# Interleaving the first expert units with the last router stage of an attention-plus-experts block

**Profiler page.** The page is one execution under the profiler, slowest core; times in us unless marked ns, Lnnn a source line. Parts: engine busy times, 40 slices in busy tenths (PEclk is TensorE's granted clock), DMA queues, the critical chain, the costliest instruction groups (busy, mean ns, idle before and its releaser), DMA issues.

```text
span 248.4 us, 7380 instructions
## 1 busy us (share of the span) xinstructions
PE 211.4 (85%) x2827; PEld 136.1 (55%) x2828; DVE 146.5 (59%) x534; ACT 180.3 (73%) x257; POOL 113.0 (45%) x192
## 2 busy tenths in 40 slices
PE   7895976784999999999599999999989649999970
PEld 2483662342543534442256567667756438999960
DVE  6988987802668395320013865755462556899960
ACT  2669746994698999999589989899999623344420
POOL 8700680663411414157356653262353200778783
PEclk9999795897799999999689999999999955999995
DMA  5400064445971243434212231233231051343342
GB/s 157 131 1 0 3 154 124 103 107 131 226 239 46 55 100 91 103 94 136 74 47 82 65 110 56 76 110 108 67 109 30 11 150 57 91 54 33 32 36 20
DMA packets 24925, 21.26 MB, mean 86 GB/s; under 512 B 3486, under 2 KB 20399, under 8 KB 24884
## 3 DMA queue, kind: packets, MB, share of 16 engines
q1 hardware_dynamic: 21812, 18.17, 27.6%
q0 software_dynamic: 3072, 2.54, 6.6%
HBM read 8.13 MB, written 5.34 MB: 54 GB/s over the span
## 4 chain that ended last, share of the span: by engine, by line
PE 60%; DVE 17%; ACT 12%; issue 7%; POOLq 1%; POOL 1%; ACTq 0%; DVEq 0%
PE psV L1443 22%; PE psS L1411 11%; ACT pbuf L713 9%; PE psS L1536 7%; PE psS L1591 3%; PE psM L1591 3%; PE psM L1477 2%; PE psM L1482 2%; DVE bst L761 2%; PE psM L1487 2%; PE psM L1457 2%; PE psS L1292 1%; DVE stack L789 1%; ACT xn L617 1%; PE psM L1304 1%
## 5 line engine op out<-in xcount | busy, mean ns | idle before, releaser
L713 ACT ACTIVATE pbuf<-psS 128x1024 f32<-128x1024 f32 x144 | 135.4, 1065 | 15.8 <-PE psS L1411 10.6
L572 POOL TENSOR_SCALAR_AFFINE_SELECT pbuf<-pbuf 128x256 f32<-128x256 f32 x128 | 53.2, 436 | 85.7 <-ACT pbuf L713 85.1
L1443 PE MATMUL psV<-pbuf,vz 128*18 128x128 f32 (+1 forms) x1760 | 79.9, 317 | 0.9 <-DVE ots L1003 0.9
L1443 PEld LDWEIGHTS psV<-pbuf,vz 128*18 128x18 f32 x1760 | 46.1, 100 | 26.3 <-issue 17.4
L1411 PE MATMUL psS<-stack 64*128 64x256 bf16 (+3 forms) x480 | 50.0, 306 | 9.3 <-issue 6.4
L1411 PEld LDWEIGHTS psS<-stack 64*128 64x128 bf16 x480 | 17.4, 96 | 37.5 <-issue 17.8
L595 POOL DMA_INDIRECT out<-sq,back x16 | 24.9, 1556 | 6.7 <-issue 3.0
L733 ACT ACTIVATE qkn<-psS,b1c 128x128 f32<-128x128 f32 x32 | 10.0, 363 | 17.0 <-PE psS L1536 16.9
L1003 DVE COPY ots<-psV 128x512 f32<-128x512 f32 x8 | 5.5, 689 | 26.3 <-PE psV L1443 26.3
L1536 PE MATMUL psS<-xeT,stack 128*128 128x128 f32 x128 | 19.0, 296 | 0.0
L558 POOL DMA_INDIRECT dispatched<-h,slot x14 | 13.8, 984 | 9.4 <-DVE slot L1126 5.7
(11 more groups left out here) (210 smaller groups left out, 281.1 us busy)
## 6 DMA issues: line engine op xcount, KB each, us to landing
stack<-parts SPq DMA_DIRECT2D x88, 64.0 KB, 2.1
stack<-in_L_ffn_w SPq DMA_DIRECT2D x32, 128.0 KB
dispatched<-zeros SPq DMA_DIRECT2D x8, 132.0 KB, 2.7
dispatched_last<-zeros SPq DMA_DIRECT2D x8, 132.0 KB, 2.5
xe<-dispatched SPq DMA_DIRECT2D x4, 264.0 KB, 4.0
xt<-in_L_attn_x SPq DMA_DIRECT2D x2, 512.0 KB, 3.8
stack<-spare SPq DMA_DIRECT2D x4, 256.0 KB, 6.6
out<-xt SPq DMA_DIRECT2D x3, 256.0 KB, 2.6
```

What stands on the lines that cost most here:

```text
L572: ins = nc.gpsimd.affine_select(out=v, in_=v, compare_op=ALU.is_ge, fill=0.0, base=0, pattern=[[0, 2], [1, P]], channel_multiplier=-1)
L713: nc.scalar.activation(pbuf[n % NPB][:, :, :], psS[n % NPS][:, :, :], ACT.Exp).then_inc(s_exp, 1)
L1443: ins = T_.matmul(psV[r0:r0 + 2 * VW, c[0] * P:(c[0] + len(c)) * P], vz[:, b * NT + j, p // 4, p % 2 * 2 + g, z:z + 2 * VW], src[:, at[0]: ...
```

**Starting point.**

| what | value |
|---|---|
| time, median of three runs | 250.81 us |
| the profiled execution's own time / its span | 250.26 / 248.4 us |
| TensorE busy | 211.4 us (85%) |
| ScalarE busy | 180.3 us (73%) |
| VectorE busy | 146.5 us (59%) |
| GpSimd busy | 113.0 us (45%) |
| chain that ended last, by engine | PE 60%, DVE 17%, ACT 12%, issue 7% |

**Computes.**

```python
h = layernorm(x) * (1 + ca) + sa                 # x: (2, 1024, 128), mod rows from silu(c) @ wmod
x = x + ga * attention(h)                        # 16 heads of 8, causal, layernormed q and k
h = layernorm(x) * (1 + cb) + sb
# experts: 2048 tokens, top-1 of 8, capacity 256 each, in order of tokens
pos = cumsum(onehot) * onehot - 1
expert_inputs = einsum('gtd,gtec->gecd', h, dispatch)
y = relu(expert_inputs @ w1 + b1) @ w2 + b2      # w1: 128x512, w2: 512x128 for each expert
x = x + gb * combine(y, gate)
```

**Patch.** The steps of stages two and three (counted from nought) stand at other units; the fourth stage's last step moves from unit 138 to 130, and its two scatters to units 133 and 134. In the last round the units that hold a masked block come first. On VectorE and TensorE, the first two expert units (and a third transpose) are placed between the last router stage's steps, and their rectification is VectorE's alone. The ring of output and factor buffers grows from four to eight. At the boundary between the two halves, unit 7 is finished ahead of the numbering and the transpose of unit 8. GpSimd waits for the last stage's plain write to the output only at the second half.

```diff
-        return units
+        return units if i < NT - 2 else sorted(units, key=lambda unit: not any(j == t for _, j, t in unit))
...
-          (90, 1, "turn_h"), (92, 1, "logits"), (96, 2, "turn"), (98, 2, "project"), (100, 1, "counts"),
-          (102, 2, "rstd"), (106, 2, "centre"), (108, 2, "modulate"), (110, 2, "turn_h"), (112, 2, "logits"),
-          (118, 3, "turn"), (120, 3, "project"), (122, 2, "counts"), (124, 3, "rstd"), (126, 3, "centre"),
-          (127, 3, "modulate"), (128, 3, "turn_h"), (130, 3, "logits"), (138, 3, "counts")]
+          (90, 1, "turn_h"), (92, 1, "logits"), (96, 2, "turn"), (98, 2, "project"), (99, 2, "rstd"),
+          (100, 1, "counts"), (102, 2, "centre"), (104, 2, "modulate"), (106, 2, "turn_h"), (108, 2, "logits"),
+          (114, 2, "counts"), (118, 3, "turn"), (120, 3, "project"), (121, 3, "rstd"), (122, 3, "centre"),
+          (123, 3, "modulate"), (124, 3, "turn_h"), (126, 3, "logits"), (130, 3, "counts")]
...
-    ROUTER_EXP = {n + 6: stage for n, stage, step in AT if step == "logits"}
-    SCATTERS = {n: 1 for n in (62, 63, 64, 65, 108, 109, 110, 111, 130, 131, 132, 133)}
+    ROUTER_EXP = {n + (6 if stage < 2 else 3): stage for n, stage, step in AT if step == "logits"}
+    SCATTERS = {n: 1 for n in (62, 63, 64, 65, 108, 109, 110, 111, 120, 121, 122, 123, 133, 134)}
...
-    NY = 4
+    NY = 8
+    EARLY = 2
...
-            pool.wait_ge(f_o, 16 * STAGES)
+            pool.wait_ge(f_o, 16 * (STAGES - 1))
             for n, (half, e) in enumerate(UNITS):
+                if n == E:
+                    pool.wait_ge(f_l, 16)
...
             for n, (half, e) in enumerate(UNITS):          # ScalarE
+                if n < EARLY:
+                    continue
...
+            def rectify(n, chunks):                        # VectorE
+                e = UNITS[n][1]
+                for f in chunks:
+                    dve.wait_ge(h_mm, 2 * n + f // 2 + 1)
+                    if n >= 2:
+                        dve.wait_ge(y_mm, n - 1)
+                    ins = V.tensor_scalar(hid[:, n % 2, f, :], psS[n % 2][:, f // 2, P * (f % 2):P * (f % 2) + P],
+                                          b1c[:, f, e:e + 1], 0.0, ALU.add, ALU.max)
+                if chunks[-1] == FC - 1:
+                    ins.then_inc(h_v, 1)
...
+            with dve.If(wait_for_last == 0):
+                take(0)
+                number(0)
+            divide(NR - 1)
+            with dve.If(wait_for_last == 0):
+                take(1)
+            router(STAGES - 1, "turn")
+            with dve.If(wait_for_last == 0):
+                rectify(0, (0, 1))
+            router(STAGES - 1, "project")
+            router(STAGES - 1, "modulate")
+            with dve.If(wait_for_last == 0):
+                rectify(0, (2, 3))
+            router(STAGES - 1, "turn_h")
+            with dve.If(wait_for_last == 0):
+                rectify(1, (0, 1))
+            router(STAGES - 1, "logits")
+            with dve.If(wait_for_last == 0):
+                rectify(1, (2, 3))
+                take(2)
+            router(STAGES - 1, "counts")
...
+            factor(0)
+            finish(0)
+            number(1)
+            for n in range(2, len(UNITS)):
+                if n == E + 1:
+                    number(3)
+                if n + 1 < len(UNITS) and n + 1 != E:
                     take(n + 1)
+                rectify(n, (2, 3))
+                if n == 2:
+                    factor(1)
                 factor(n)
-                if n >= 1:
+                if n != E:
                     finish(n - 1)
+                if n == E - 1:
+                    finish(n)
+                    number(2)
+                    take(E)
...
+            with pe.If(wait_for_last == 0):                # TensorE
+                pe.wait_ge(x_d[0], 16)
+                rows_T(0)
+            to_tokens(NR - 1, 4, len(ORDER) - len(STEPS))
+            with pe.If(wait_for_last == 0):
+                rows_T(1)
+                hidden(0)
+            router(STAGES - 1, "turn", NR)
+            with pe.If(wait_for_last == 0):
+                hidden(1)
+            router(STAGES - 1, "project", NR)
+            router(STAGES - 1, "turn_h", NR)
+            router(STAGES - 1, "logits", NR)
+            with pe.If(wait_for_last == 0):
+                rows_T(2)
+                outputs(0)
+            router(STAGES - 1, "counts", NR)
...
-            for n in range(len(UNITS)):
-                if 2 <= n + 1 < len(UNITS):
-                    rows_T(n + 1)
-                if n:
-                    hidden(n)
-                if n >= 1:
-                    outputs(n - 1)
+            for n in range(2, len(UNITS)):
+                hidden(n)
+                if n != E:
+                    outputs(n - 1)
+                if n + 1 < len(UNITS) and n + 1 != E:
+                    rows_T(n + 1)
+                if n == E - 1:
+                    outputs(n)
+                    rows_T(E)
             outputs(len(UNITS) - 1)
```

More of the change, by code:

```diff
@@ L282, in adaln_block @@
             "p (b f c) -> p b f c", b=2, f=FC)
-        ye = sq[:, 0, :].rearrange("p (y d) -> p y d", y=NY)
-        yw = gsign[:, :, :, :].rearrange("p b i d -> p (b i) d")
+        ye = sq[:, :, :].rearrange("p i (y d) -> p (i y) d", d=D)
+        yw = qkf[:, :, :].rearrange("p i (y d) -> p (i y) d", d=D)
         b2b = xn
@@ L378, in adaln_block @@
         f_o = sem("f_o")
+        f_l = sem("f_l")
         K_POOL = 4
@@ L468, in write_result @@
                 sp.dma_start(out[b].rearrange("(t p) d -> p t d", p=P)[:, t0:t0 + count, :],
-                             xt[:, first:first + count, :]).then_inc(f_o, 16)
+                             xt[:, first:first + count, :]).then_inc(f_l if r == STAGES - 1 else f_o, 16)
             write_result(0)
@@ L1155, in take @@
                     dve.wait_ge(h_mm, 2 * (n - 1))
-                V.tensor_copy(xeT[:, n % 2, :], psO[n % 2][:, 0:P]).then_inc(x_cp, 1)
+                V.tensor_copy(xeT[:, n % 2, :], (psV if n == 1 else psO[1])[:, 0:P]).then_inc(x_cp, 1)
             dve.wait_ge(c_fl, 1)
@@ L1194, in _ @@
                         divide(TOKENS_AT[m])
[L1195 to L1213, removed]
+            def rectify(n, chunks):
[8 more added lines that the diff above has]
+                    ins.then_inc(h_v, 1)
             def finish(n):
@@ L1222, in finish @@
                     dve.wait_ge(y_d[n % NY], 16 * (n // NY))
-                link(V.tensor_tensor(ye[:, n % NY, :], (psN, psM)[n % 2][:, 0:D], b2b[:, e, :], ALU.add))
+                link(V.tensor_tensor(ye[:, n % NY, :], (psN, psV)[n % 2][:, 0:D], b2b[:, e, :], ALU.add))
                 V.tensor_tensor(ye[:, n % NY, :], ye[:, n % NY, :], yw[:, n % NY, :], ALU.mult).then_inc(y_cp, 1)
@@ L1228, in factor @@
                 half, e = UNITS[n]
-                dve.wait_ge(w_a, n + 1)
+                if n < EARLY:
+                    link(V.tensor_scalar(yw[:, n % NY, :], modr[:, 0, 3, :], xe[:, half, e, D + 1:D + 2], None,
+                                         ALU.mult))
+                else:
+                    dve.wait_ge(w_a, n + 1 - EARLY)
                 link(V.scalar_tensor_tensor(out=yw[:, n % NY, :], in0=modr[:, 1, 3, :],
@@ L1232, in factor @@
                                             op0=ALU.mult, op1=ALU.add))
-            for n, (half, e) in enumerate(UNITS):
-                if n % GROUP == 1 and n // GROUP + 1 < 2 * SPE:
-                    number(n // GROUP + 1)
-                if 2 <= n + 1 < len(UNITS):
-                    take(n + 1)
[L1239 to L1245, removed]
+            dve.wait_ge(c_f2, 1)
@@ new lines, in _ @@
+            wait_for_last = read_flag(dve, late, "late")
+            with dve.If(wait_for_last == 0):
[11 more added lines that the diff above has]
+                rectify(0, (2, 3))
@@ new lines, in _ @@
+            router(STAGES - 1, "turn_h")
[6 more added lines that the diff above has]
+            router(STAGES - 1, "counts")
+            with dve.If(wait_for_last != 0):
+                for group in range(2):
+                    dve.wait_ge(x_d[group], 16)
+                    add_last(group)
+                dve.wait_ge(f_l, 16)
+                number(0)
+                take(0)
+                take(1)
+                rectify(0, (0, 1, 2, 3))
+                rectify(1, (0, 1, 2, 3))
+                take(2)
@@ L1516, in rows_T @@
                 half, e = UNITS[n]
-                pe.wait_ge(x_i, n // GROUP + 1)
-                if n < 2:
+                if n == 0:
+                    pe.wait_ge(s_exp, TOTAL)
+                elif n == 1:
                     pe.wait_ge(o_cp, NR)
-                    pe.wait_ge(s_exp, TOTAL)
                 else:
-                    pe.wait_ge(x_cp, n - 1)
-                T_.transpose(psO[n % 2][:, 0:P], xe[:, half, e, 0:D], ident[:, :]).then_inc(x_T, 1)
+                    pe.wait_ge(x_i, n // GROUP + 1)
+                    pe.wait_ge(x_cp, n)
```

(19 more changed lines are left out.)

**After the run.** The edit cost 8.6% of the run time.

The changed kernel takes 272.2 us (median of four runs, 268.77 to 274.29) against 250.16 us; the ratio is 1.086, with a 95% interval of 1.071 to 1.102. Executions fall into a fast and a slower state, and the ratio goes by the fast runs of either kernel, which leaves out the 274.29 us. The profiled execution took 271.88 us, its span is 270.1 us.

A forecast was written before the change was run, and what follows sets the result against it. It took TensorE to set the pace of the expert units, GpSimd's adds close behind; savings of 2.0 and 4.0 us against costs of 1.5, 3.0 and 0.7, with half the clock gain, gave -1.8 us: 249.0 us, range 245.8 to 252.2.

The forecast's parts named there:

- the 0.7 us that it put on the packed steps: Router stages two and three: VectorE's tile statistics have fewer units to hide behind, some 0.7 us of TensorE's waiting.
- the pace of the expert units: Expert units: TensorE sets the pace, GpSimd's output adds close behind at 1.84 us each; no term in the sum.
- two savings, of 2.0 and 4.0 us: End of attention and behind the last slot: about 2.0 us and some 4 us off TensorE's path.
- clock gain of 1 to 2 us: TensorE's path: a clock that stays up would give 1 to 2 us more; half was counted.
- the sum of -0.8 us: TensorE's path: two savings and three costs together, -2.0 - 4.0 + 1.5 + 3.0 + 0.7 us.
- The 2.0 us that the moved last step was to free: End of attention: the fourth stage's last step leaves, and the copy of the last sums no longer waits, about 2.0 us.
- The 4 us from two units done early: Behind the last slot: two units of hidden products and one of outputs are already done, saving some 4 us.
- The router's chain: Last router stage, copy to slot, 14 us: first units' products ahead of "project" and "counts" cost 0 to 3, say 1.5.
- The boundary of the halves: Between units 7 and 8: the emptied pipeline waits for rectification, finish, numbering, transpose and copy, an estimated 3 us cost.

**Why the prediction was wrong.**

The prediction was 249.0 us, a change of about -1.8 us; the kernel takes 272.2 us against 250.16 us, ratio 1.086 (1.071 to 1.102). **Two causes make most of the 22 us.** The router's steps of stages two and three stand so close together that TensorE, and then ScalarE, stop in the middle of attention: with only those lists put into the kernel before, it took 261.42 us against 250.4 us, ratio 1.046. And each expert unit's transpose stands directly ahead of the products that need it: with the transpose alone put back ahead of the preceding unit's products, the changed kernel took 263.64 us, ratio 1.057. With turn_h (TensorE's transpose of a stage's rows when VectorE has normalized them) and logits two units later, the router's exponential back at six units, the transpose ahead and the pipeline not emptied between the halves, it took 255.75 us against 249.64 us, ratio 1.033 (1.018 to 1.048). What stayed is 4.8 us between the profiled executions: 2.5 us in attention, whose cause is open, 2.0 us in the last router stage, 0.7 us behind it, less 0.5 us of an earlier start.

Two steps of the prediction failed most: the 0.7 us that it put on the packed steps, and the pace of the expert units, on which it put nothing. Its two savings, of 2.0 and 4.0 us, failed as well. (Half of its clock gain of 1 to 2 us makes the sum of -0.8 us one of -1.3 to -1.8 us; it took the far end, which is a small matter beside these.)

**The stall in attention: the wait was named, its cost set too low by more than ten times.** The prediction put 0.7 us on the fewer units behind which VectorE's statistics can hide. The last 40 units' exponentials took 48.14 us in place of 38.80, 9.3 us more. From "project" (TensorE's products that give the stage's rows) to "turn_h", stage two now has 8 units in place of 12 and stage three 4 in place of 8. TensorE's products are issued in one order, so at turn_h it waits 2.36 and 2.16 us for VectorE, with the next scores behind that wait; before, it waited 1.15 us, at stage three alone. These 3.4 us more are already five times the 0.7 us, and the prediction had nothing for what stands behind that wait. ScalarE stands at the router's exponential, now three units behind the logits: when it begins at 168.96 us, the scores for the next unit had been made at 166.5 us. The Trainium skill, Perfetto Trace Analysis (Tensor Engine Instruction), says that the execution queues of ScalarE, VectorE and GpSimd are strictly first in, first out, and that TensorE's can pull weight loads ahead; the trace agrees, as ScalarE stood idle for some 2.5 us with those scores made, the second part of its gap of 4.70 us.

Either wait mended alone gave little. With the exponential alone at six units the stretch stayed at 48.81 us; with turn_h alone two units later it was 45.43 us; with both, 41.29 us. The single steps are little or no larger than the spread between executions (the same attention gave 48.14 to 49.87 us); the pair is well above it, and with the expert units already mended it took the kernel from 264.26 to 255.75 us. The clock has a part that was not separated: behind TensorE's stop of 2.34 us in the kernel with the exponential alone at six units the granted clock was 0.50 from 165 to 170 us, and a pair of units' value products took 1.91 in place of 1.07 us. With both mended it stayed at 1.00 throughout.

**The pace of the expert units was taken over from the kernel before, and it changed.** The prediction counted which work moved ahead of the last slot and left the loop's new order on TensorE out. It had been transpose of unit n+1, hidden of n, outputs of n-1; now the transpose comes last, and the next unit's hidden products wait for it and for VectorE's copy. A unit takes 2.54 us in place of 1.89. With the transpose ahead, still through the one buffer that the change leaves for it, most units took 1.90 us again, so neither the single buffer nor VectorE's work set the 2.54 us. Twelve units at 0.64 us are 7.7 us, near the 8.6 us (by the medians; 7.4 us by the ratios) that this edit gave back.

**The 2.0 us that the moved last step was to free did not exist.** The prediction read the copy of the last sums as waiting from 193.9 to 195.92 us behind that step's VectorE work, because the chain of waits passes through it. TensorE's timeline of the kernel before shows the last value products filling that very time:

```profile
192.61 1.07 PE L1443 MATMUL psV<-pbuf,vz 128*18 128x128 f32 x32
...
193.79 1.94 PE L1443 MATMUL psV<-pbuf,vz 128*18 128x128 f32 x64
```

They end at 195.73 us, and the copy cannot begin sooner than that: 0.19 us was to be had. In the changed kernel, with that step out of the way, the copy begins 0.07 us behind the last value products.

**The 4 us from two units done early could not come either.** TensorE did get its lead: it began unit 2's hidden products 1.5 us ahead of the last slot, in place of 2.6 us behind it. But GpSimd's adds follow the last two scatters of the router, 1.84 us apart. Before, the first began 4.34 us behind the last slot and sixteen of them took 29.05 us to the last one's start; 15 intervals of 1.84 us are 27.6 us. In the changed kernel the first add begins 3.50 us behind the slot. So some 0.84 + 1.45 = 2.3 us was the most in this order of GpSimd's work, however early TensorE is. In the kernel with everything mended the end lies 39.35 us behind the slot (253.2 - 213.85), against 38.63 us before: there the early units bought nothing, as units 2 to 15 took 32.8 us on TensorE in place of 28.0, with a wait of 1.89 us for the second half's numbering among them.

**The router's chain** was put at 1.5 us more, and from the copy to the slot it took 15.33 in place of 13.85 us. The size agrees and the reason only in part: the first expert transpose now stands ahead of the last sums' own and waits 1.64 us for expert rows still on their way from DRAM, so the sums' transpose begins 1.08 us behind the copy's end in place of 0.05 us:

```profile
207.29 0.33 PE L1565 MATMUL psS<-ident,xe 128*128 128x128 f32 x1 [1.64 <-DMA xe<-dispatched]
207.49 0.63 PE L1498 MATMUL psM<-ident,ots 128*128 128x128 f32 x4
```

That the size agrees is in part luck: the clock stayed up for longer (0.83 from 210 to 215 us, against 0.50 from 200 to 205 us before, both some 4 to 9 us behind the copy), and the prediction had no such wait.

**The boundary of the halves**, put at 3 us, is not settled. In the changed kernel unit 8 stands 5.56 us behind unit 7, 3.0 us more than the pace, and units 8 and 9 run at the low clock (2.07 and 2.08 us in place of 1.16); but the kernel that takes the boundary without emptying the pipeline took 264.26 us, no less than the 263.64 us with the transpose ahead alone. In that kernel TensorE still waits 1.88 us there, for VectorE's numbering.

**What to carry to other kernels.**

When a step moves closer to the one that feeds it, put the feeding engine's whole run of work, from the trace, against the units in between, and ask what stands in line behind each wait, on every engine in turn: the second engine's queue can cost as much as the first's. When a loop is rearranged, write down its order on each engine and look for a result needed at once by the next instruction. A piece on the chain of waits is no saving until it is seen that no other engine was still busy to the same moment, and before work is moved ahead of a tail, the tail's slowest follower (here the adds, 1.84 us each) sets the most it can give.

**What the runs showed that was not expected.**

TensorE's clock could fall to the low one of its two levels, 1.2 in place of 2.4 GHz, behind a short stop in the middle of dense work, and the stop's length alone did not tell whether it would. With only the router's lists put into the kernel before, a stop of 2.35 us was followed by a granted clock of 0.50 from 170 to 175 us and value products of 1.91 in place of 1.07 us, while a later stop of 2.37 us in the same execution left it at 1.00. In the changed kernel the products right behind the stop of 2.36 us still ran at full pace (1.07 us), and the fall came behind a further stop of 1.36 us (0.66 from 170 to 175 us). With turn_h alone two units later, stops of no more than 0.81, 0.53 and 1.36 us from 164 to 172 us stood ahead of the fall (0.69 in the same window). In the kernel ahead of the change, a single stop of 1.15 us left the clock at 1.00, and with turn_h and the exponential both later, so did stops of up to 0.82 us from 155 to 195 us.
